# Scatter order, waits and tail writes ahead of the expert loop of a decoder layer

## The edit

Group 13's eight scatters stand in iteration 21 right behind the gates of its batch, where they stood at the end of that iteration; group 14's take that place, and in the last iteration only group 15's are left. Within a group the four scatters of the first list now come ahead of the four of the second. Those of the second list of group 15 signal a semaphore of their own, `sent_last`. SyncE waits for all other scatters and the first list's eight tails before its first load. The second list's eight tails are written by SyncE, not ScalarE, between the loads of block 7 and block 8, and SyncE waits for them and for `sent_last` before its loads of the second list. ScalarE does a Gelu of one column ahead of the expert loop.

```diff
--- before.py
+++ after.py
@@ -71,7 +71,8 @@
 BATCHES = [(0, 2), (2, 5), (5, 8), (8, 11), (11, 13), (13, 15), (15, 16)]
 ENDS = {e - 1: k for k, (s, e) in enumerate(BATCHES)}
 ROWS = 8
-SCATTER = {1: [0], 2: [1], 4: [2], 5: [3], 6: [4], 7: [5], 8: [6], 9: [7], 10: [8], 11: [9], 12: [10, 11], 13: [12], 14: [13], 15: [14, 15]}
+SCATTER = {1: [0], 2: [1], 4: [2], 5: [3], 6: [4], 7: [5], 8: [6], 9: [7], 10: [8], 11: [9], 12: [10, 11], 13: [12], 14: [14], 15: [15]}
+AT_GATES = {14: [13]}
 
 
 def live(name, g):
@@ -210,6 +211,7 @@
         sums = sb("sums", [P, 2, 2])
         rowf = sb("rowf", [P, 2])
         none = sb("none", [P, 2])
+        warm = sb("warm", [P, 1])
         tab = sb("tab", [P, 8])
         tab_i = sb("tab_i", [4, P], I32)
         xt = sb("xt", [P, RING, ROW])
@@ -259,6 +261,7 @@
         stats3, moments3, rs3_part, rs3_ready = sem("stats3"), sem("moments3"), sem("rs3_part"), sem("rs3_ready")
         xn3_ready, chosen, placed, eg_ready = (sem("xn3_ready"), sem("chosen"), sem("placed"), sem("eg_ready"))
         sent = [sem(f"sent{m}") for m in range(ROWS)]
+        sent_last = sem("sent_last")
 
         gate_steps = sem("gate_steps")
         counted = sem("counted")
@@ -365,13 +368,18 @@
 
         def ffn_load(sp):
             sp.wait_ge(tables_ready, 1)
-            sp.wait_ge(tails_in, NREG * 16)
+            sp.wait_ge(tails_in, E * 16)
             for m in range(ROWS):
-                sp.wait_ge(sent[m], NG // ROWS * T * 2 * 16)
+                sp.wait_ge(sent[m], (NG // ROWS * 2 - (m == (NG - 1) % ROWS)) * T * 16)
             sp.wait_ge(cleared, CLEARS * 16)
 
             def body(k, r, u):
                 slot, used, _, j, n = block_at(k, r, u, 0)
+                if isinstance(r, int) and (k, r, u) == (0, 1, 0):
+                    write_tails(sp, range(E, NREG))
+                if isinstance(r, int) and (k, r, u) == (1, 0, 0):
+                    sp.wait_ge(tails_in, NREG * 16)
+                    sp.wait_ge(sent_last, T * 16)
                 at_least(sp, y_sent[slot], used * 16)
                 at = sp.value_load(entry(k, j), min_val=0, max_val=EMPTY)
                 sp.dma_start(xt[:, slot], expert_rows[ds(at, BLK), :]).then_inc(xt_in[slot], 16)
@@ -464,6 +472,7 @@
                     act.wait_ge(h_filled, n + 1)
                     act.activation(hT[:, slot % 4, :], S[:, slot % 4, :], ACT.Gelu).then_inc(hT_ready, 1)
 
+            act.activation(warm[:], ones[:, 0:1], ACT.Gelu)
             act.wait_ge(ffn_in, 32)
             act.wait_ge(tables_ready, 1)
             ffn(act, body, 1)
@@ -1165,7 +1174,6 @@
                     x3n_T(g)
 
             iterations(body)
-            write_tails(act, range(E, NREG))
             ffn_scalar(act)
             store_out(act)
 
@@ -1287,20 +1295,21 @@
                 pool.tensor_tensor(row[:, at:at + w, P + 2], eg[:, 0:w], row[:, at:at + w, P + 1], ALU.mult)\
                     .then_inc(gate_steps, 1)
 
-            def scatter(step):
-                for g in SCATTER.get(step, []):
+            def scatter(groups):
+                for g in groups:
                     k = batch_of(g)
                     pool.wait_ge(gate_steps, k * 3 + 3)
                     pool.wait_ge(xn3_ready, (g + 1) * T)
                     wait_apart(pool, placed, (k + 1) * PLACE)
-                    for b in range(T):
-                        n = (g - BATCHES[k][0]) * T + b
-                        for v in range(2):
+                    for v in range(2):
+                        for b in range(T):
+                            n = (g - BATCHES[k][0]) * T + b
                             pool.indirect_dma_start(
                                 out=expert_rows,
                                 out_offset=bass.IndirectOffsetOnAxis(ap=slot[:, k % 4, v, n:n + 1], axis=0),
                                 in_=row[:, g % ROWS * T + b, :], in_offset=None,
-                                bounds_check=EMPTY - 1, oob_is_err=False).then_inc(sent[g % ROWS], 16)
+                                bounds_check=EMPTY - 1, oob_is_err=False)\
+                                .then_inc(sent_last if (g, v) == (NG - 1, 1) else sent[g % ROWS], 16)
 
             pool.wait_ge(weights_in, 80)
             pool.wait_ge(hmask_ready, 2)
@@ -1310,6 +1319,7 @@
                 g = i - 7
                 if 0 <= g < NG:
                     gates(g)
+                    scatter(AT_GATES.get(g, []))
                 g = i - 4
                 if 0 <= g < NG:
                     times_gamma(g)
@@ -1341,7 +1351,7 @@
                     inverse_root(hrs, hshift, hmv, EPS_ATTN_LN, hmoments, hrs_part, hrs_ready, hn_ready, g)
                 g = i - 7
                 if 0 <= g < NG:
-                    scatter(g)
+                    scatter(SCATTER.get(g, []))
 
             iterations(body)
             ffn_scatter(pool)
```

## The computation

```python
# B = 64, S = 128, H = 128; E = 8 experts, FFN = 512, K = 2; float32
x = x + attention(layernorm(x))             # linear attention, 16 heads
x = x + cross_attention(layernorm(x), ctx)  # softmax over 77 keys
x = x + moe(layernorm(x))

def moe(x, router_w, w1, w2):
    N = 64 * 128
    x_flat = x.reshape(N, 128)
    C = max(1, int(1.25 * N / E * K))       # places per expert and list
    probs = softmax(x_flat @ router_w.T)
    top_v, top_i = top_k(probs, 2)
    top_v = top_v / sum(top_v)
    out = 0
    for k in range(2):                      # the two lists: first and second choice
        eid = top_i[:, k]
        onehot = one_hot(eid, E)
        pos = take_along_axis(cumsum(onehot, axis=0), eid) - 1
        keep = pos < C
        slot = where(keep, eid * C + pos, E * C)
        buf = zeros((E * C + 1, 128)).at[slot].add(x_flat * keep)
        h = gelu(einsum('ech,ehf->ecf', buf[:E * C].reshape(E, C, 128), w1))
        y = einsum('ecf,efh->ech', h, w2)
        out += y.reshape(E * C, 128)[min(slot, E * C - 1)] * (top_v[:, k] * keep)
    return out
```

## Where the time went without the edit

| | |
|---|---|
| median of 3 runs | 938.59 us (934.87 to 941.96) |
| the profiled execution's own time | 938.48 us |
| its span in the trace | 936.7 us |
| TensorE matmul (PE) | 786.7 us busy, 84% of the span |
| VectorE (DVE) | 651.4 us, 70% |
| ScalarE (ACT) | 596.8 us, 64% |
| GpSimd (POOL) | 574.0 us, 61% |

### One profiled run, no edit

One profiled execution on the slowest core, in us unless ns is written; L12 is line 12 of the kernel. 1 busy time (PEld: TensorE's weight loads), 2 busy tenths in 40 slices (PEclk: granted clock), 3 DMA queues, 4 the chain that ended last, 5 costly groups with the idle time before them and its releaser, 6 DMA issues.

```text
span 936.7 us, 24287 instructions
## 1 busy us (share of the span) xinstructions
PE 786.7 (84%) x6735; PEld 669.3 (71%) x6735; DVE 651.4 (70%) x1838; ACT 596.8 (64%) x1212; POOL 574.0 (61%) x755
## 2 busy tenths in 40 slices
PE   2679998999899989998998885149999999999960
PEld 1456776777677767776776664149999999999960
DVE  1578998988998899889988772315554455555534
ACT  2457886879688977897785762026666666666630
POOL 7364645678658888888887773735455555455540
PEclk9869998999999999999998986569999999999985
DMA  8931110122011111101120012412222223333329
GB/s 211 392 108 16 17 17 1 21 37 40 2 17 40 31 24 26 40 25 28 28 40 24 16 47 103 92 50 72 67 66 65 66 56 99 103 99 98 98 83 316
DMA packets 125882, 65.13 MB, mean 70 GB/s; under 512 B 65627, under 2 KB 119105, under 8 KB 125536
## 3 DMA queue, kind: packets, MB, share of 16 engines
q1 hardware_dynamic: 106800, 41.15, 17.8%
q0 software_dynamic: 8704, 17.00, 5.6%
q10 hardware_dynamic: 10288, 5.89, 2.1%
HBM read 33.29 MB, written 31.75 MB: 69 GB/s over the span
## 4 chain that ended last, share of the span: by engine, by line
PE 54%; DVE 20%; issue 10%; ACT 6%; POOL 6%; DMA 3%; SPq 0%; DVEq 0%; POOLq 0%; ACTq 0%
PE S L411 14%; PE PT L422 13%; PE bank L712 6%; PE bank L584 6%; DVE S L1447 3%; POOL expert_rows L1299 3%; PE S L672 2%; ACT v L1024 2%; PE PT L693 2%; PE bank L590 2%; PE bank L402 2%; PE bank L723 2%; DVE st L1366 2%; DVE z L1468 1%; DVE z L1458 1%
## 5 line engine op out<-in xcount | busy, mean ns | idle before, releaser
L477 POOL DMA_INDIRECT y_rows<-x_hg,xt x144 | 143.2, 995 | 147.7 <-DVE x_hg L436 125.3
L411 PE MATMUL S<-xtT,hs_hn 128*128 128x128 f32 x1152 | 158.3, 281 | 0.4
L1299 POOL DMA_INDIRECT expert_rows<-row,slot x128 | 130.4, 1019 | 45.0 <-issue 42.7
L422 PE MATMUL PT<-xb_xbeta,z 128*128 128x128 f32 x1152 | 152.1, 275 | 0.0
L411 PEld LDWEIGHTS S<-xtT,hs_hn 128*128 128x128 f32 x1152 | 141.1, 193 | 5.9 <-issue 1.6
L422 PEld LDWEIGHTS PT<-xb_xbeta,z 128*128 128x128 f32 x1152 | 140.2, 192 | 0.0
L463 ACT COPY xb_xbeta<-w_s 128x512 f32 x144 | 89.0, 618 | 76.8 <-PE PT L422 62.4
L465 ACT ACTIVATE z<-S 128x512 f32<-128x512 f32 x144 | 86.0, 597 | 59.8 <-PE S L411 59.8
L443 DVE COPY hs_hn<-w_s 128x512 f32 x144 | 61.6, 428 | 83.5 <-PE S L411 44.8
L712 PE MATMUL bank<-w_s,v 128*64 128x128 f32 (+1 forms) x1536 | 102.9, 285 | 6.2 <-DVE ao L1479 6.2
L712 PEld LDWEIGHTS bank<-w_s,v 128*64 128x64 f32 (+1 forms) x1536 | 87.8, 142 | 20.4 <-issue 16.7
(11 more groups left out here) (188 smaller groups left out, 1565.1 us busy)
## 6 DMA issues: line engine op xcount, KB each, us to landing
xt<-expert_rows SPq DMA_DIRECT2D x144, 65.5 KB, 1.8
y_rows<-zeros SPq DMA_DIRECT2D x16, 512.0 KB, 6.5
xs<-x SPq DMA_DIRECT2D x16, 256.0 KB, 3.8
w_s<-w SPq DMA_DIRECT2D x2, 2048.0 KB, 9.0
qT_cT<-y_rows SPq DMA_DIRECT2D x16, 256.0 KB
w_s<-y_rows SPq DMA_DIRECT2D x16, 256.0 KB, 4.4
out<-w_s ACTq DMA_DIRECT2D x16, 256.0 KB, 4.9
y_rows<-x_hg,xt POOLq DMA_INDIRECT x144, 2.3
```

Of the source, the lines that this page charges most:

```text
L411: ins = pe.matmul(S[:, slot % 4, c * BLK:(c + 1) * BLK], w1_e[:, slot % 2, c * P:(c + 1) * P], xtT[:, slot % 2, :], start=True, stop=True)
L422: ins = pe.matmul(PT[slot % 2][:, 0:P], hT[:, slot % 4, c * BLK:(c + 1) * BLK], w2_e[:, slot % 2, c * P:(c + 1) * P], start=(c == 0), stop ...
L477: pool.indirect_dma_start(out=y_rows[kt], out_offset=bass.IndirectOffsetOnAxis(ap=xt[:, slot, P:P + 1].bitcast(U32), axis=0), in_=ys[:, sl ...
L1299: pool.indirect_dma_start(out=expert_rows, out_offset=bass.IndirectOffsetOnAxis(ap=slot[:, k % 4, v, n:n + 1], axis=0), in_=row[:, g % ROW ...
```

## Expected

The hand-over was taken as bound by GpSimd's scatters ahead of SyncE's first load, the later loop by TensorE: 938.6 - 14.1 + 1.1 = 925.6, with a little for scatter contention 926.3 us, range 922.0 to 931.0.

## Timing with the edit

The edit saved 0.94% of the run time.

The changed kernel took 926.72 us (median of 20 executions, 923.31 to 937.35) and the kernel before 935.93 us beside it (20 executions, 930.61 to 941.96): a ratio of 0.9906, 95% interval 0.9883 to 0.9928, so 8.8 us less, between 6.7 and 11.0. One of the changed kernel's 20 executions, the one of 937.35 us, is a slow one; the ratio is that of the means without it, while the medians differ by 9.2 us. The time fell inside the forecast range; the gain was forecast 12.3 us, on a median of three executions that lay 2.7 us above that of twenty. The profiled execution took 925.06 us, its span is 923.3 us.

What follows compares the result with a forecast made beforehand.

Steps and rivals of the forecast that it cites:

- the wait for the last scatter holds the first load: Hand-over to the expert loop: the last scatter ends at 617.55 us, SyncE's first block load follows at 618.79.
- eight scatters fit in an idle gap of 12.51 us of GpSimd: GpSimd waiting for moments: group 13's eight scatters need about 10.2 us, 11 with the slower first, so they fit.
- four more need not be waited for: Behind the last gates: SyncE waits only for its first four scatters, the fourth landed near 602.3 us.
- the loop passes the shift on: Rest of the expert loop: bound by TensorE at 1.00 of the clock, busy 100.00 of 100 us, it passes the shift on.
- The early Gelu: Ahead of the expert loop on ScalarE: its table load was hidden before, so loading it early gives nothing.
- the start of the loop, forecast 14.1 us earlier: SyncE's first load: the first list's tails end later than the scatters, at 603.46 instead of 617.55 us, about 14.1 earlier.
- the stall at block 8, forecast 1.1 us: TensorE in the expert loop: block 8 lands near 622.9 us, wanted at about 621.8; a stall of about 1 us.
- freeing ScalarE of its tails gives nothing: ScalarE at the hand-over: being free of tails gives nothing, as its copy at 603.94 us was long ahead.
- about 1: SyncE behind the first eight loads: about 1 us each, loads end near 612.7 us and tails near 621.

## Review

### Why the prediction was right in direction and too high in gain

**The main cause.** The kernel is 8.8 us faster (6.7 to 11.0) because eight indirect scatters, 1.27 us apart on GpSimd, no longer stand between the last gates and the expert loop. Moving group 13's scatters alone, with every other part as before, made the kernel 11.7 us faster (ratio 0.9875, 0.9852 to 0.9898). The changed kernel with just that move undone took the time of before (ratio 1.000, 0.998 to 1.0021). The other two parts, waiting for one list only and writing the second list's tails inside the loop, together gave nothing that could be measured. Against group 13's move alone they brought TensorE's first block 3.4 us forward and lost 4.1 us in the first nine blocks.

**The mechanism forecast** was: the wait for the last scatter holds the first load, eight scatters fit in an idle gap of 12.51 us of GpSimd, four more need not be waited for, and the loop passes the shift on. The first, third and last of these held: from block 9 to the end the traces before and after take 298.95 and 299.30 us. The early Gelu had nothing to give, as forecast: before, ScalarE's table load took 1.28 us at 604.58, long ahead of the first Gelu at 624.06. The gap held in four of the five traces with the moved scatters, with 1.6 to 1.7 us to spare. In the changed kernel's own trace TensorE had a granted clock of 0.82 in that stretch instead of 0.67 (36 matmuls of the attention stage took 2.20 us instead of 3.85), the moments were ready sooner, and the scatters held them back 2.85 us. So a gap read from one execution with the lower clock was taken as the gap; with the higher clock it was too short. What that costs on average, one trace of each kernel can't say.

**The step that failed first: the start of the loop, forecast 14.1 us earlier, came 12.3 earlier.** The forecast took the end of the row of SyncE's first eight tails (8.24 us) as their landing. It is the end of their issuing. In the changed kernel the row ended at 596.77 us; the last tail, issued at 596.44, landed 2.22 us later, at 598.66, and SyncE waits for that. The 1.89 us between the two are the shortfall. In the trace before, this landing could not be seen, as SyncE went on waiting for scatters until 617.55 us. The Trainium skill, page "DMA: Bandwidth & Descriptors", section "Anatomy of one DMA — SWDGE (gpsimd) path", puts the fixed cost of a DMA at about 2 us, most of it the receipt of the write by its memory. It says so of GpSimd's DMAs; the 2.22 us here are of SyncE's own and lie close to it, and no run here splits them.

**The step that failed most: the stall at block 8, forecast 1.1 us, cost 5.05 us.** It was foreseen where it is, and mis-sized three times. Eight loads and eight tails took 17.96 us of SyncE's time, 1.12 us each with the register load of the address, and not "about 1"; the row of tails before says so too, as its 8.24 us hold seven steps and one issue of about 0.34, 1.13 us a step. Block 8's load landed in 2.53 us, not 1.9. With those the wait was 3.08 us. Then the lower clock: behind the wait two groups of eight matmuls took 1.92 and 1.76 us in place of 1.06 (0.89 apart), and block 8 to block 9 took 3.57 us instead of 1.89, a further 1.7 us that was not thought of. This is the size in one execution, and it varies: with group 13's move undone the same loads and tails left a wait of 1.58 us and no low clock behind it. Twice as many tails there made the kernel about 9.9 us slower than the changed one, and took 7.4 us more of SyncE and 6.8 us more of the first nine blocks in the trace, so the issuing is on the path. Writing them one behind each later load removed the wait altogether and gained 4.3 us up to block 9, of which it gave 1.4 back.

**The forecast that freeing ScalarE of its tails gives nothing was wrong for the start of the loop.** With its eight tails back on ScalarE, at the same moment as SyncE's, the stall was gone (block 0 to 9 in 16.71 us instead of 22.02) but TensorE's first block came 2.6 us later, as SyncE's last tail took 5.08 us to land and not 2.22. What ScalarE's tails cost is not ScalarE's time but, as the traces point, the DMA engines'. In the time of the kernel the two ways of writing could not be told apart (ratio 0.9901 and 0.9906). The Trainium skill has the rule, in "DMA: Bandwidth & Descriptors", section "Issuing engines are not separate DMA queues": such transfers "interleave with each other, regardless of the engine that started them". The traces agree: DMA engines 50 to 90% busy in most slices with three writers, about 30% with two, the scatters' median landing 4.8 us against 2.9; in the kernel before it was 4.7 us while both engines wrote tails and 2.3 behind them.

**Why the time fitted nevertheless: by luck.** The forecast time was 926.3 us and the median measured 926.72. But the forecast gain was 12.3 us and the measured one 8.8, and the forecast started from 938.6 us, a median of three executions, where twenty gave 935.93. Two errors of about 3 us cancelled. The single executions of the kernel before lie between 930.61 and 941.96 us, and those with the higher mean clock are the shorter ones (928.4 us of span at 0.939, 936.7 at 0.923, in one set of 17). The two profiled executions differ by 13.4 us, and that must not be read as the gain: 4.96 us of it stands ahead of the moved scatters, where the seven traces differ by up to 5 us with the granted clock and not with the edits.

**What stays open.** Whether the changed kernel is slower than group 13's move alone: the traces give 36.3 and 35.6 us from the tail addresses to block 9, the ratios 0.9906 and 0.9875 with overlapping intervals. The move alone gave 11.7 us by its ratio and 7.9 in its trace, and what lies between is not explained. Nor do 6 executions each settle if writing the second list's tails on ScalarE (0.9901) or one behind each later load (0.9886) is better than the changed kernel.

### What to carry to other kernels

When a wait is taken from a queue's head, list what the same engine must issue next and give each item its full price (1.12 us for a load with its address here, sixteen of them 18 us), and compare with how long the ring feeds the consumer; a wait that empties it can be paid again as time at the lower clock (one of 3.08 us was, one of 1.58 us was not). A gap that one trace shows is the gap at the clock of that trace. A row of DMA issues in a trace ends when the last is issued, so add its landing, above all where another wait hides it in the old kernel. Cut two traces at events ahead of and behind the change before subtracting them, and try each part alone: here moving eight scatters was the whole gain.

### What the runs showed of the hardware

- TensorE's matmuls of 128x128, eight in a row, took 1.06 us at the granted clock of 1.00 (2.4 GHz) and up to 1.92 us at 0.50 (1.2 GHz). After a wait of 1.58 us they came back at 1.06; after one of 3.08 us two groups took 1.92 and 1.76 us, and after 8.82 us three took 1.92, 1.92 and 1.81. The Trainium skill, "TensorE: Matmul & The Clock Gate", section "Part 1: The HAM clock gate", describes these two levels, set by how busy the array has recently been; the rows agree.
- The time from block 0 to block 3, with the clock low at the start of the loop, was 5.34 to 6.66 us in seven traces of the same code.
- SyncE issued 65.5 KB block transfers whose addresses it loads from memory 1.1 us apart; the last of eight writes landed after 1.95 to 2.22 us with one such stream beside the scatters (three traces) and after 5.08 us with two (one trace).
- GpSimd issued nearly all its scatters about 1.27 us apart, whatever else was written; they landed after a median of 4.6 to 4.8 us beside two streams of tails (three traces), 2.8 to 2.9 beside one (two traces), and 2.3 beside none (two traces).
